# Reciprocals of eight sums with GpSimd writing the broadcasts, and other places in the period for TensorE's pieces of an attention stage

**Profiler page.** The page is one execution under the profiler, slowest core; times in us unless marked ns, Lnnn a source line. Parts: engine busy times, 40 slices in busy tenths (PEclk is TensorE's granted clock), DMA queues, the critical chain, the costliest instruction groups (busy, mean ns, idle before and its releaser), DMA issues.

```text
span 980.6 us, 16866 instructions
## 1 busy us (share of the span) xinstructions
PE 848.0 (86%) x4880; PEld 647.0 (66%) x4880; DVE 723.4 (74%) x1711; ACT 641.8 (65%) x1454; POOL 61.1 (6%) x98
## 2 busy tenths in 40 slices
PE   6999798887999999999967677878888869898996
PEld 4663338886787899977722355555555544798896
DVE  5347786775989788775689489988988886555674
ACT  2547594555988768765646477777877768543476
POOL 1000001100002010000010000000000000112011
PEclk9998999999999999999979799999998999998798
DMA  3260001000000000000000565565756520000022
GB/s 97 75 235 6 0 0 44 0 0 23 1 0 22 1 1 1 0 2 0 1 0 0 116 143 130 129 148 112 163 112 151 112 60 1 1 0 1 12 76 86
DMA packets 42912, 50.58 MB, mean 52 GB/s; under 512 B 6384, under 2 KB 24944, under 8 KB 42352
## 3 DMA queue, kind: packets, MB, share of 16 engines
q1 hardware_dynamic: 41440, 49.57, 20.7%
q10 hardware_dynamic: 1296, 0.42, 0.2%
q0 software_dynamic: 128, 0.00, 0.0%
HBM read 12.21 MB, written 4.19 MB: 17 GB/s over the span
## 4 chain that ended last, share of the span: by engine, by line
PE 57%; DVE 19%; issue 9%; ACT 8%; SPq 4%; DMA 1%; DVEq 1%; ACTq 0%
PE bank L1063 54%; SPq L381 4%; PE bank L1276 3%; DVE ring L621 2%; DVE ring L709 2%; DVE ring L696 2%; DVE pts L718 2%; ACT hl_hi L911 2%; ACT ring L974 1%; DVE ring L680 1%; ACT y_hi L931 1%; DVE hl_lo L666 1%; DMA stk<-spl 1%; DVE ring L656 1%; DVE X L583 1%
## 5 line engine op out<-in xcount | busy, mean ns | idle before, releaser
L954 ACT ACTIVATE ring<-bank,bl 128x512 f32<-128x512 f32 (+1 forms) x252 | 154.6, 651 | 58.3 <-PE bank L1063 56.8
L974 ACT ACTIVATE ring<-ring,den 128x256 f32<-128x256 f32 x256 | 127.6, 502 | 53.0 <-DVE den L696 51.7
L696 DVE CUSTOM_DVE_ANT_0 ring<-bank,mbias 128x256 f32<-128x256 f32 x256 | 96.8, 418 | 35.9 <-PE bank L1063 35.6
L1276 PE MATMUL bank<-ident,ring 128*128 128x128 f32 x512 | 82.0, 285 | 30.3 <-DVE pts L718 29.0
L1063 PE MATMUL bank<-stk 128*128 128x256 f32 x256 | 77.5, 386 | 25.1 <-DVE den L696 14.2
L1063 PE MATMUL bank<-hl_hi,w_hi 128*128 128x512 f32 (+1 forms) x252 | 93.5, 371 | 5.2 <-DVE hl_lo L666 2.9
L1063 PE MATMUL bank<-hl_hi,w_lo 128*128 128x512 f32 (+1 forms) x252 | 93.4, 371 | 0.0
L1063 PE MATMUL bank<-hl_lo,w_hi 128*128 128x512 f32 (+1 forms) x252 | 93.4, 371 | 0.0
L431 POOL COPY ring<-X 128x512 f32 (+1 forms) x64 | 43.2, 675 | 768.2 <-PE bank L1063 426.8
L1276 PEld LDWEIGHTS bank<-ident,ring 128*128 128x128 f32 x512 | 60.3, 145 | 37.4 <-DVE pts L718 26.8
L1063 PEld LDWEIGHTS bank<-stk 128*128 128x128 f32 x256 | 43.5, 201 | 58.9 <-DVE den L696 25.1
(11 more groups left out here) (210 smaller groups left out, 2087.1 us busy)
## 6 DMA issues: line engine op xcount, KB each, us to landing
stk<-spl SPq DMA_DIRECT2D x256, 128.0 KB, 2.4
ring<-in_x_tok SPq DMA_DIRECT2D x32, 128.0 KB, 2.2
X<-in_x_feat SPq DMA_DIRECT2D x4, 1024.0 KB, 8.9
out_x<-ring SPq DMA_DIRECT2D x32, 128.0 KB, 1.8
ring<-in_wih_t SPq DMA_DIRECT2D x4, 256.0 KB, 2.6
ring<-in_whh_t SPq DMA_DIRECT2D x4, 256.0 KB, 3.0
adjs<-in_adj SPq DMA_DIRECT2D x1, 256.0 KB, 3.1
adjt<-in_adj_t SPq DMA_DIRECT2D x1, 256.0 KB, 3.4
```

What stands on the lines that cost most here:

```text
L696: ins = dve.tensor_tensor_reduce(pr(j0)[:, h * N:(h + 1) * N], bank[3 + j0 % 2][:, h * N:(h + 1) * N], mbias[:, r, h, :], -1.0, -NEG, ALU. ...
L954: act.activation(ring[:, 2 * gate + u, 0:width], bank[2 * gate + u][:, 0:width], ACT.Tanh if gate == 2 else ACT.Sigmoid, bias=bl[:, p - 1, ...
L974: ins = act.activation(pr(j0)[:, h * N:(h + 1) * N], pr(j0)[:, h * N:(h + 1) * N], ACT.Exp, scale=-1.0, bias=den[:, j0, h:h + 1], accum_ou ...
L1276: ins = pe.transpose(bank[5 + j2 % 2][:, q * P:(q + 1) * P], pr(j2)[:, q * P:(q + 1) * P], ident[:, :])
```

**Starting point.**

| | before |
|---|---|
| median of three runs | 987.62 us (987.56 to 990.82) |
| profiled execution, its own time | 982.39 us |
| profiled execution, span | 980.6 us |
| busy over the span: TensorE, VectorE, ScalarE, GpSimd | 848.0, 723.4, 641.8, 61.1 us |
| busy in 640 to 680 us (40 us of the attention stage): TensorE, VectorE, ScalarE, GpSimd | 31.98, 34.10, 29.44, 1.23 us |
| share of the DMA engines in the same 40 us | 0.63 |
| wide reciprocals on VectorE, whole program | 64, 56.3 us, 921 ns each |

**Computes.**

```python
qkv = h @ W
qkv = qkv.reshape(Bn, Nn, 3, H, HEAD_DIM).transpose(2, 0, 3, 1, 4)
q, k, v = (qkv[0], qkv[1], qkv[2])
mask = jnp.where(adj == 0, -jnp.inf, 0.0)
scores = jnp.einsum('bhid,bhjd->bhij', q, k) / np.sqrt(HEAD_DIM) + mask
attn = jax.nn.softmax(scores, axis=-1)
out = jnp.einsum('bhij,bhjd->bhid', attn, v)
```

**Patch.** VectorE takes the reciprocals of a half period's eight sums in one small instruction, into two spare columns of `den`. GpSimd, which until now only copied the stage's input, multiplies ones by them into the 128x128 arrays that VectorE wrote before. K's projection and its split move from unit 1 to unit 4 of the period, V's from unit 3 to unit 5; the copies of the transposed units are taken up four units after the scores (three before), the product with V seven (five), the copy of the transposed reciprocals seven (six), and the last multiplication eight (seven).

```diff
-        Q_AT, K_AT, V_AT, V_COPY_AT = 0, 1, 3, 6
-
-        EXP_LAG, TURN_LAG, RC_LAG, AV_LAG, RC_COPY_LAG, OUT_LAG = 1, 3, 2, 5, 6, 7
+        Q_AT, K_AT, V_AT, V_COPY_AT = 0, 4, 5, 6
+
+        EXP_LAG, TURN_LAG, TURN_COPY_LAG, RC_LAG, AV_LAG, RC_COPY_LAG, OUT_LAG = 1, 3, 4, 2, 7, 7, 8
...
-            copies("ln2", "v_pe", "xs_a")
+
+            def attend(t, u, k):
+                if inside(t, T):
+                    pool.wait_ge(s["ln2"], t + 1)
+                    if past(t, 2):
+                        pool.wait_ge(s["v_pe"], t - 1)
+                    pool.tensor_copy(xs_r(u), X[:, cols(t, W)]).then_inc(s["xs_a"], 1)
+                for lag, b in ((2, 1), (1, 0)):
+                    old = older(t, u, k, lag, T)
+                    if old:
+                        t1, _, _ = old
+                        pool.wait_ge(s["rc"], 2 * t1 + (b + 1))
+                        if past(t1, 1):
+                            pool.wait_ge(s["rc_t"], 2 * t1 + (b - 1))
+                        for r in range(2):
+                            one = den[:, 4 * b + r:4 * b + r + 3:2, 4:6].rearrange("p x (h o) -> p x h o", o=1)
+                            heads = lambda v: v.rearrange("p (x h c) -> p x h c", x=2, h=2)
+                            ins = pool.tensor_tensor(heads(rc_r(b, r)), one.to_broadcast([P, 2, 2, DH]),
+                                                     heads(ones[:, :]), ALU.mult)
+                        ins.then_inc(s["rc_b"], 1)
+            over(pool, T, 2, attend, 4)
...
                         if past(t1, 1):
-                            dve.wait_ge(s["rc_t"], 2 * t1 + (b - 1))
-                        for r in range(2):
-                            one = den[:, 4 * b + r:4 * b + r + 3:2, 2:4].rearrange("p x (h o) -> p x h o", o=1)
-                            ins = dve.reciprocal(rc_r(b, r).rearrange("p (x h c) -> p x h c", x=2, h=2),
-                                                 one.to_broadcast([P, 2, 2, DH]))
-                        ins.then_inc(s["rc"], 1)
-                    w = unit(t, u, j, TURN_LAG, T)
+                            dve.wait_ge(s["rc_b"], 2 * t1 + (b - 1))
+                        dve.reciprocal(den[:, 4 * b:4 * b + 4, 4:6], den[:, 4 * b:4 * b + 4, 2:4]).then_inc(s["rc"], 1)
+                    w = unit(t, u, j, TURN_COPY_LAG, T)
                     if w and w[2] not in ACT_TURNS:
...
                         ins.then_inc(s["ex"], 1)
-                    w = unit(t, u, j, TURN_LAG, T)
+                    w = unit(t, u, j, TURN_COPY_LAG, T)
                     if w and w[2] in ACT_TURNS:
...
-                        pe.wait_ge(s["rc"], 2 * t3 + (b + 1))
+                        pe.wait_ge(s["rc_b"], 2 * t3 + (b + 1))
```

More of the change, by code:

```diff
@@ L191, in build_program @@
         names += ["xs_a", "q_pe", "k_pe", "v_pe", "q_hi", "k_hi", "q_lo", "k_lo", "v_c", "stk00", "stk01", "stk10", "stk11", "s_done",
-                  "max_on", "mx", "ex", "tp", "tp_a", "tp_d", "av", "rc", "rc_t", "rc_c", "av_c"]
+                  "max_on", "mx", "ex", "tp", "tp_a", "tp_d", "av", "rc", "rc_b", "rc_t", "rc_c", "av_c"]
         names += ["xs_e", "xqv", "xq_c", "xv_c", "xq_l", "xv_l", "z_done", "z_c", "lr", "e_done", "e_c",
```

**Predicted.** The copies' loop was to bound the attention stage: 3.7 + 3.2 + 11.4 plus queues, taken as 18.9 us, 2.3 above now, for 15 periods about 34 us, less some 2 in the drain: 1020 us, range 998 to 1040.

**After the run.** New time over old: 1.0724, so slower.

| | before | after |
|---|---|---|
| median | 987.71 us (four runs, 987.56 to 990.82) | 1060.03 us (four runs, 1058.2 to 1061.98) |
| profiled execution, its own time and span | 982.39, 980.6 us | 1061.98, 1060.2 us |

The changed kernel takes 1.0724 times as long (95% interval 1.0695 to 1.0754): 72 us slower. From the page of the changed kernel: the busy line, the chain of waits by engine and by line (SPq is the queue of SyncE, which issues the copies), and the group of the score matmuls with the idle time before them.

The account below looks back on a forecast made before the run.

Parts of the forecast that it names:

- the direction: Whole kernel: slower was given 0.78, faster 0.16, within half a per cent 0.06.
- The loop that the prediction named: Attention stage: unit 2's scores, K, its split, sixteen stacking copies, next scores of unit 2; 18.3 to 19.5 us, taken as 18.9.
- the present period: Attention stage before the change: repeats every 16.6 us, read from reciprocals at 640.94 and 657.57.
- start of K to the end of its low part: K's projection and split: 4.6 us before, some 1.7 waiting behind a reciprocal; 2.9 to 3.5 should remain, 3.2 in the sum.
- further waits in the queues of VectorE and ScalarE: VectorE's and ScalarE's queues, on top of 3.7 + 3.2 + 11.4, bring the loop to 18.3 to 19.5 us.
- The last term: Sixteen copies from K's low part to the next scores of unit 2: 15 issues of 0.60 plus 2.4 to landing, 11.4 us.
- The first term: TensorE between unit 2's scores and K: two units of scores and transposes, value product, transposed reciprocals; 3.7 us.
- the drain: End of the attention stage: the reciprocals' saving stays there, some 2 us off the slowdown.
- A slack that was not there: Stacking copies before the change: about two microseconds to spare before the scores of unit 2.
- The part that was right, and hidden: Wide reciprocals off VectorE: about 3.5 us a period; with this alone the period could fall to about 14 us.

**Why the prediction was right on the direction and wrong on the size.**

**The cause of the loss.** The kernel became slower by 72 us because K's projection went from unit 1 to unit 4. The low part of K's split releases the sixteen copies that stack Q and K for the scores, and all of them must have landed before the third unit's scores of the next period. With K alone put back in unit 1 and everything else kept, the kernel took 964.8 us in place of 1060.0; the old kernel with only the places of K and V changed took 1039.9. With K left in unit 4 but half as many copies (Q's low part left out) it took 988.9. In the trace after the change TensorE waits twice per period, 2.98 and 3.55 us in one of them, and both waits end with these copies.

**The loop that the prediction named is the one that ends the period.** It was put as the way from the scores of unit 2 to K, over K's split, then the copies, back to the scores of unit 2. That is what the chain of waits shows now, piece by piece: from 565 to 860 us, 43.2% of it are issues of the copies and 11.8% their landings. The size came out short, 1020 us forecast and 1060 measured, in three terms of the sum.

**The first term that failed: the present period.** The prediction took 16.6 us, from two reciprocals one period apart, and reckoned fifteen such periods. Fifteen periods of the old stage took 232.5 us, 15.5 each, so 17 us of the slowdown were missing before the loop was even costed. The old stage had two kinds of periods. Two neighbours, by the starts of Q's projection (busy time of each engine, then the granted clock, the DMA share and GB/s):

```profile
628.74:643.79 15.05, 12.16 (x98) 8.58 (x97) 13.82 (x46) 11.85 (x40) 0.61 (x1) 1.00 0.63 139
643.79:660.51 16.72, 13.57 (x98) 9.40 (x97) 13.94 (x48) 11.96 (x40) 0.62 (x1) 0.90 0.57 126
```

Of thirteen such periods seven took 15.0 to 15.1 us at a granted clock of 1.00, and six 16.6 to 16.7 at 0.90. The prediction read one of the six; the same trace held the others.

**The second: the loop was costed too short, at 18.9 us; it measured 20.48 in one period and 20.63 as the mean of fifteen.**

| part of the loop | predicted, us | measured, us |
|---|---|---|
| scores of unit 2 to the start of K | 3.7 | 4.43 |
| start of K to the end of its low part | 3.2 | 3.60 |
| end of the low part to the next scores of unit 2 | 11.4 | 12.45 |
| further waits in the queues of VectorE and ScalarE | 0.6 | in the rows above |
| sum | 18.9 | 20.48 |

The last term was mis-sized because an issue was taken as 0.60 us; the next follows after 0.64. Fifteen steps of 0.64 are 9.65 us, the last landing 2.50, and 0.30 pass at the two ends: 12.45.

The first term was taken from rows at full clock. In the new loop TensorE stands idle for 3.35 us just before, and the granted clock after that is 0.58, then 0.50, that is 1.2 in place of 2.4 GHz. The product with V took 1.93 us there and 1.07 at full clock in the same period, four transposes 1.06 and 0.60. So the work behind this wait ran slower too, and here that work lies in the loop. The Trainium skill, "TensorE: Matmul & The Clock Gate", section "HAM oscillation — how this bites in real kernels", tells of a matmul loop that waits for DMA in each turn and so starts each turn at the lower clock; the trace agrees, with 0.50 after the wait of 3.35 us.

**The third, a small one: the drain.** The prediction took off 2 us there, for the reciprocals' saving; the drain, from the last projection of V to the stage's last multiplication, became 3.1 us longer (30.4 to 33.5 us).

Together: the prediction gave 34 us to the fifteen periods; 17 us of base and 26 us of loop (1.7 a period) were missing, and the traces show 77.

**A slack that was not there.** The prediction gave the copies of the old kernel two microseconds to spare. From 600 to 720 us TensorE waited for them all the same (total us, times, longest):

```profile
PE bank L1063 <- DMA stk<-spl: 3.4, 6, 1.2
```

So in some of its periods the old kernel had no slack at all between the copies and the scores.

**The part that was right, and hidden.** The wide reciprocals did hold the old kernel: with the small ones and GpSimd's broadcasts alone, places and lags as before, it took 952.4 us, 0.965 of before, and its period fell to 13.95 us, near the 14 that the prediction took for this part of the change alone. Its periods from 612 us on ran at a granted clock of 1.00, where six of thirteen ran at 0.90 before, so part of the saving is work that no longer meets the lower clock. GpSimd's two broadcasts of a half take 0.76 us and in the changed kernel are done some 11 us before they are read. The change brings such a saving and then loses it and 72 us more in the new loop.

**What the product's place did.** Moving the product with V two units later put it ahead of K on TensorE, inside the loop. With it put back the changed kernel took 1027.3 us, so 33 of the 72 us go through that one piece. With K in unit 1 again it lies outside the loop, and with the same lag the kernel took 964.8 us.

**Left open.** Why the kernel with K back in unit 1 is 12 us slower than the one with only the reciprocals changed (the later lags, or V in unit 5) was not separated. Nor was what holds the kernel with K in unit 4 and eight copies 24 us above the one with K in unit 1, at a granted clock of 0.91 against 1.00 over 600 to 720 us. Nor was it tried whether the copies issued from two queues would shorten the row. On that the Trainium skill, "DMA: Bandwidth & Descriptors", section "Rules for kernel authors", says that issuing from several engines brings no bandwidth and only saves the sequencer's issue time; no run here shows it, but issue time is 9.65 us of this loop's 20.48.

**What to carry to other kernels.**

Before a piece of work is moved for balance, follow what it releases: here one projection, moved by three units of eight, had twelve microseconds of copies behind it, and no engine's busy share showed that. Cost the loop from a wait back to itself, in the order of each engine's list, and take the period from the mean of many, not from one: here one at a granted clock of 0.90 was 1.6 us longer than one at 1.00. For a row of copies behind one release, count the issues, and where a loop makes TensorE wait, see by the granted clock whether the work behind the wait must be priced at the lower level.

**What the runs showed of the hardware.**

- Copies between places in SBUF, with 64 rows each, leave one queue every 0.64 us whether a row is 2 KB or 1 KB; the time from issue to landing falls from 2.4 to 2.0 us (medians). Whether fewer rows would be quicker to issue was not tried.
- A reciprocal of 128 elements a partition takes 921 ns on VectorE, one of 8 elements 198 ns.
- GpSimd's multiplication that writes 128x128 takes 402 ns, less than half of VectorE's reciprocal of that size.
- At the lower granted clock the product with V takes 1.93 us in place of 1.07, and four transposes 1.06 in place of 0.60.
